# VectorE copies p's transpose, GpSimd adds two tiles of four in the last entry, and the output scale gets a second bank

**Trace summary.** How to read it: one execution, slowest core, us unless ns; L and a number is a source line. 1 busy time by engine, 2 the same in 40 slices (tenths; PEclk the granted TensorE clock), 3 DMA queues, 4 the chain that set the end, 5 groups by cost and what they waited for, 6 DMA issues and landing times.

```text
span 409.7 us, 6138 instructions
## 1 busy us (share of the span) xinstructions
PE 375.7 (92%) x1982; PEld 198.7 (49%) x1982; DVE 215.1 (53%) x412; ACT 210.6 (51%) x354; POOL 244.4 (60%) x237
## 2 busy tenths in 40 slices
PE   0759989999999999999999999999999999998894
PEld 0645645655554545454545454555554555554331
DVE  5652332256953345365943245465933245366995
ACT  1567976465844334465834344456734344465552
POOL 3351205999789433199899241399899151499022
PEclk9979999999999999999999999999999999999998
DMA  7999995907765353267566253276566445262366
GB/s 238 416 410 411 411 421 158 354 2 258 256 207 207 102 206 107 99 239 276 206 207 218 102 193 142 100 252 225 209 206 208 161 146 187 103 226 103 136 241 239
DMA packets 40957, 87.98 MB, mean 215 GB/s; under 512 B 4698, under 2 KB 5850, under 8 KB 38618
## 3 DMA queue, kind: packets, MB, share of 16 engines
q1 hardware_dynamic: 40922, 87.53, 58.5%
HBM read 53.67 MB, written 33.55 MB: 213 GB/s over the span
## 4 chain that ended last, share of the span: by engine, by line
PE 71%; DMA 9%; POOL 7%; ACT 6%; issue 3%; SPq 1%; DVE 1%; ACTq 1%; POOLq 0%; DVEq 0%
PE ps_m L849 22%; PE ps_pre L998 20%; PE ps_x_T L826 11%; DMA x_rows<-in_L_ffn_weight_dram 9%; PE ps_p_T L835 7%; POOL x_rows L436 6%; PE ps_oscale L996 6%; PE ps_pre L849 2%; ACT scaled L535 2%; ACT scaled L592 2%; PE ps_p_T L843 1%; ACT m_rows L512 1%; PE ps_p_T L858 1%; ACT x_T L509 1%; SPq L311 0%
## 5 line engine op out<-in xcount | busy, mean ns | idle before, releaser
L436 POOL TENSOR_TENSOR x_rows<-x_rows,bias_rows 128x512 f32<-128x512 f32 x128 | 158.0, 1273 | 14.0 <-DMA bias_rows<-in_L_ffn_bias_dram 14.0
L803 DVE TENSOR_TENSOR ps_pre<-ps_pre,scaled 128x512 f32<-128x512 f32 x124 | 86.3, 696 | 141.8 <-ACT scaled L592 113.2
L509 ACT ACTIVATE x_T<-ps_x_T 128x512 f32<-128x512 f32 x128 | 73.9, 597 | 112.4 <-PE ps_x_T L826 98.9
L998 PE MATMUL ps_pre<-m_rows,p_T 128*128 128x512 f32 x256 | 131.3, 593 | 0.3 <-DVE x_rows L794 0.3
L849 PE MATMUL ps_m<-sign_w_T,g_parts 128*128 128x512 fp8e4 x448 | 104.6, 381 | 0.0
L592 ACT ACTIVATE scaled<-ps_oscale 128x512 f32<-128x512 f32 x128 | 76.3, 596 | 25.3 <-PE ps_oscale L996 25.1
L826 PEld LDWEIGHTS ps_x_T<-ident,x_rows 128*128 128x128 f32 x512 | 61.3, 142 | 55.6 <-issue 47.6
L794 DVE TENSOR_TENSOR x_rows<-ps_pre,x_rows 128x512 f32<-128x512 f32 x124 | 85.6, 690 | 3.3
L462 POOL TENSOR_TENSOR g_parts<-g_full,g_parts 128x512 f16<-128x512 f32 x24 | 27.9, 1161 | 88.3 <-ACT g_parts L503 88.3
L826 PE MATMUL ps_x_T<-ident,x_rows 128*128 128x128 f32 x512 | 76.0, 277 | 0.0
L849 PEld LDWEIGHTS ps_m<-sign_w_T,g_parts 128*128 128x128 f16 x448 | 43.7, 98 | 55.6 <-issue 13.3
(11 more groups left out here) (109 smaller groups left out, 166.1 us busy)
## 6 DMA issues: line engine op xcount, KB each, us to landing
x_rows<-in_x_dram SPq DMA_DIRECT2D x32, 1024.0 KB, 5.1
out_dram<-x_rows SPq DMA_DIRECT2D x31, 1024.0 KB, 4.3
x_rows<-in_L_ffn_weight_dram SPq DMA_DIRECT2D x16, 1024.0 KB, 11.0
a_cols<-in_L_cond_A_dram SPq DMA_DIRECT2D x1, 1024.0 KB, 6.1
m_rows<-in_L_cond_B_dram SPq DMA_DIRECT2D x1, 1024.0 KB, 9.0
bias_rows<-in_L_ffn_bias_dram SPq DMA_DIRECT2D x1, 1024.0 KB, 10.5
out_dram<-x_rows SPq DMA_DIRECT2D x4, 256.0 KB, 3.2
out_scale_stack<-p_T SPq DMA_DIRECT2D x9, 32.0 KB
```

Source lines behind the costliest of these rows:

```text
L436: nc.gpsimd.tensor_tensor(xs, xs, biasb[:, q * QW:(q + 1) * QW], ALU.add).then_inc(xbias_ok, 1)
L509: nc.scalar.activation(xT[:, u % XTB], psT[:, u % 2, :].rearrange("p (t n) -> p t n", t=T), ACT.Copy).then_inc(xT_ok, 1)
L803: V.tensor_tensor(to, pre, by, ALU.mult).then_inc(mul_done, 1)
L998: mm(psPre[:, bank(k, s)], pT[:, k.par, t, :], m[:, sl], start=True, stop=True).then_inc(pre_done, 1)
```

**Old kernel.**

| what | value |
|---|---|
| median of 3 runs | 411.36 us |
| the profiled execution: time, span | 411.48 us, 409.7 us |
| TensorE busy | 375.7 us, 92% |
| VectorE busy | 215.1 us, 53% |
| ScalarE busy | 210.6 us, 51% |
| GpSimd busy | 244.4 us, 60% |
| chain that ended last: PE, DMA, POOL, ACT | 71%, 9%, 7%, 6% |
| multiplication on VectorE (L803), mean of one | 696 ns |
| addition of x on VectorE (L794), mean of one | 690 ns |
| addition on GpSimd (L496), mean of one | 1269 ns |

**Reference program.**

```
# x: 8 entries of 512 x 2048, ids: one adapter per entry; A, B: 8 adapters of rank 16
Bx  = einsum('bni,bri->bnr', x, B[ids])
xf  = einsum('bnr,bor->bno', Bx, A[ids])              # 512 x 2048 per entry
routing   = softmax(xf @ gate_w.T)                    # 8 experts
in_scale  = routing @ in_channel_scale
out_scale = routing @ out_channel_scale
out = x + (xf * in_scale) @ sign(weight).T * out_scale + bias
```

**Patch.** VectorE instead of ScalarE copies p's transpose to SBUF, at the head of slot 15 in VectorE's order (the first entry's copy, in the prologue, stays on ScalarE). In the last entry GpSimd adds the tiles t = 0 and t = 2, and the output scale alternates between two PSUM banks, its own and m's; TensorE then waits for ScalarE's copy of two slots before instead of one.

```diff
-        POOL_T = 2
+        POOL_TS = (0, 2)
...
-            return sum(i % T != POOL_T for i in range(s + 1))
+            return sum(i % T not in POOL_TS for i in range(s + 1))
+
+        def pool_tiles(s):
+            return s + 1 - dve_tiles(s)
+
+        def os_bank(ahead, s):
+
+            return psM[:] if not ahead and s % 2 else psOs[:]
...
-                        if t >= POOL_T:
-                            sp.wait_ge(pool_out_ok, q + 1)
+                        sp.wait_ge(pool_out_ok, pool_tiles(T * q + t))
...
-                        s = T * q + POOL_T
-                        pool.wait_ge(mul_done, k.at(UN, s + OSB + 1))
-                        xs = xb[:, k.par, POOL_T, q * QW:(q + 1) * QW]
-                        nc.gpsimd.tensor_tensor(xs, xs, scaled[:, s % OSB], ALU.add).then_inc(pool_out_ok, 1)
+                        for t in POOL_TS:
+                            s = T * q + t
+                            pool.wait_ge(mul_done, k.at(UN, s + OSB + 1))
+                            xs = xb[:, k.par, t, q * QW:(q + 1) * QW]
+                            nc.gpsimd.tensor_tensor(xs, xs, scaled[:, s % OSB], ALU.add).then_inc(pool_out_ok, 1)
...
-            def evac_pr(par, count, psR=psR):
-
-
+            def evac_p(par, count):
                 act.wait_ge(pr_done, count)
                 nc.scalar.activation(pT[:, par], psP[:], ACT.Copy).then_inc(pT_ok, 1)
+
+            def evac_r(par, count, psR=psR):
+                act.wait_ge(pr_done, count)
                 nc.scalar.activation(rT[:, par], psR[0:K2], ACT.Copy).then_inc(rT_ok, 1)
...
                     if ahead and s == PTR:
-                        evac_pr(1 - k.par, k.at(1, 2))
+                        evac_r(1 - k.par, k.at(1, 2))
...
-                    if not ahead and s >= OSB and t == POOL_T:
-                        act.wait_ge(pool_out_ok, q)
+                    if not ahead and s >= OSB and t in POOL_TS:
+                        act.wait_ge(pool_out_ok, pool_tiles(s - OSB))
                     else:
                         act.wait_ge(mul_done, k.at(UN, s + 1))
-                    nc.scalar.activation(scaled[:, s % OSB, :], psOs[:], ACT.Copy).then_inc(oscale_ok, 1)
+                    nc.scalar.activation(scaled[:, s % OSB, :], os_bank(ahead, s), ACT.Copy).then_inc(oscale_ok, 1)
...
                     first, second = SOFT.get(s, ([], [])) if ahead else ([], [])
+                    if ahead and s == PTR:
+
+                        dve.wait_ge(pr_done, k.at(1, 2))
+                        V.tensor_copy(pT[:, 1 - k.par], psP[:]).then_inc(pT_ok, 1)
                     dve.wait_ge(pre_done, k.at(UN, s + 1))
                     dve.wait_ge(oscale_ok, k.at(UN, s + 2))
                     pre, by = psPre[:, bank(k, s)], scaled[:, s % OSB]
-                    to = by if not ahead and t == POOL_T else pre
+                    to = by if not ahead and t in POOL_TS else pre
...
-                        pe.wait_ge(oscale_ok, k.at(UN, s + 1))
-                        mm(psOs[:], rT[:, k.par, t, :], oparts[:, sl], start=True, stop=True).then_inc(os_done, 1)
+                        pe.wait_ge(oscale_ok, k.at(UN, s + 1 if ahead or s < 2 else s))
+                        mm(os_bank(ahead, s), rT[:, k.par, t, :], oparts[:, sl], start=True, stop=True).then_inc(os_done, 1)
```

More of the change, by code:

```diff
@@ L560, in _ @@
             act.wait_ge(ostack_in, 16 * K2 // E)
-            evac_pr(0, 1, psR0)
+            evac_p(0, 1)
+            evac_r(0, 1, psR0)
             for u in (C + 2, C + 3):
@@ L788, in add_tile @@
                     q, t = divmod(s, T)
-                    if not ahead and t == POOL_T:
+                    if not ahead and t in POOL_TS:
                         return
@@ L960, in wait_pre @@
                         pe.wait_ge(out_ok, k.at(UN, OSB + u + 1))
-                    elif u % T == POOL_T:
+                    elif u % T in POOL_TS:
                         pe.wait_ge(mul_done, k.at(UN, OSB + u + 1))
```

**After the run.** New time over old: 1.0093, so slower.

The kernel became slower: 415.43 us (median of 4 runs, 414.18 to 415.69) against 411.34 us (411.3 to 411.4); the ratio is 1.0093, 95% interval 1.0073 to 1.0114. The profiled execution of after took 415.53 us, its span 413.7 us.

What follows compares the result with a forecast made beforehand. VectorE's in-order queue was to delay TensorE at same-adapter transitions, and TensorE's step to pace the last entry: +3.0 us for three transitions, -0.2 for the last entry, sum +2.8, giving 414.1 us, range 412.3 to 415.0.

Steps and rivals of the forecast that it cites:

- TensorE would start about 1.0 us later: Three transitions to the same adapter: p's copy waits behind VectorE's add of slot 14; +3.0 us for the three.
- New adapters: Transitions where a new m is made: m's products cover the copy of p's transpose, so no change expected.
- The last entry's gain: Last entry: VectorE loses four adds of 0.69 us; faster steps give some 1.5 us, only 0.2 net of its late start.
- a late start of 1.3: Last transition: the copy behind VectorE's add makes TensorE start at 386.61 instead of 385.34, +1.3 us.
- TensorE's step of 1.08 us "in all slots": Last entry: with the second bank and GpSimd's eight tiles, every slot takes TensorE's own 1.07 to 1.08 us.
- The way to a faster kernel: ScalarE's lighter load lets VectorE catch up by slot 15: four transitions gain 0.6 us each, 407.5 us; faster by over 0.2%: 0.10.

**Why the prediction was right in direction and too low.**

The change made the kernel slower by 4.1 us, 415.43 us against 411.34 (ratio 1.0093, 1.0073 to 1.0114). Slower was forecast, but with 414.1 us and a range of 412.3 to 415.0.

**The main cause: the copy stands too late in VectorE's order, and TensorE waits for it.** The prediction said that VectorE, one to two slots behind at a transition, would copy p's transpose only after the add of slot 14, so that TensorE would start about 1.0 us later at three of the transitions to an entry with the same adapter and 1.3 us later at the last. The trace shows 0.95 us for each of the three and 1.24 us for the last. With the copy moved alone the kernel took 415.3 us; with the copy left on ScalarE and the rest of the change kept, 409.83 us. Of the changed kernel's 4.12 us (last add against last add in the two traces) the late starts are 4.09; the low clock that followed the last of them adds 1.68, and the last entry's new plan and an earlier start ahead of entry 0 give back some 1.4 and 0.30. With the copy on VectorE but two adds and a multiplication earlier it took 408.68 us, and TensorE's wait ahead of the last entry fell from 1.90 to 0.18 us. So it is neither the engine nor the 0.68 us of the copy, but what stands ahead of it: at the last transition the copy started at 388.43, 2.2 us after the end of the transposes that it waits for (386.19). The Trainium skill's page "TensorE: Matmul & The Clock Gate" (section "Architectural detail: the array is 16× 32×32, not 1× 128×128", on engine queue depths) calls VectorE's queue strictly first in, first out. The trace agrees, as the copy followed the add of slot 14 at 387.82.

**New adapters: right.** No change was expected where m's products cover the copy; entries 2, 4 and 6 started as late against the kernel before as the entry ahead of each, within 0.02 us.

**The last entry's gain: right by its mechanism.** It was expected to win some 1.5 us by TensorE's own step of 1.08 us and by VectorE's shorter queue, against a late start of 1.3. That half of the change alone won 1.41 us.

**The step that failed: TensorE's step of 1.08 us "in all slots" of the last entry.** The prediction took TensorE's full clock for granted. The late copy left TensorE idle for 1.90 us ahead of the last entry, and from 390 to 393 us its granted clock was 0.50, 1.2 instead of 2.4 GHz: the first five slots took 7.08 us instead of 5.40, a cost of 1.68 us that the sum lacked. With eight products whose results nothing reads put into that gap, and all else as in the changed kernel, the clock stayed at 1.00 and the kernel took 413.98 us, beside the 414.1 forecast. With the copy moved alone, without the second bank, the clock fell too (0.55 from 390 to 393 us), and with the last entry's new plan alone it stayed at 1.00 there, so that plan is not what brings it down. The same page of the Trainium skill (Part 1, "What's actually happening") describes the low clock as the resting state, which activity of the array lifts, and its section "A second HAM failure mode" tells of a kernel whose short idle times between groups of products bring the clock down again and again. The trace agrees with both in so far as filling the idle time kept the clock up; in the last entry it fell once.

**The way to a faster kernel** that the prediction named (VectorE caught up in time, 407.5 us) did not come about: VectorE was as far behind as before, its add of slot 14 starting 1.63 us after the end of the transposes at the last transition in both kernels. With the copy placed earlier in VectorE's order the kernel took 408.68 us, so most of that gain was to be had by the order of the program.

**What stays open.** The three gaps of 1.6 us at earlier transitions left the clock at 1.00 in the 4 us around them; why only the last one brought it down was not tried. In the 4 us ahead of those three TensorE was busy for 3.98 to 4.00 us, ahead of the last (383.3 to 387.3) for 3.43; no run changed that. Each kernel has one trace. The changed kernel's lowest run (414.18 us) lies near the sum without the loss of clock, so the clock may not fall in every execution, but no trace of that run exists.

**What to carry to other kernels.**

When an operation moves to an engine that is half idle on average (here VectorE, busy for 53% of the span), look up what stands ahead of it in that engine's order at that moment, and put it where its operand is just ready: two adds and a multiplication earlier turned 415.4 us into 408.7. Judge the parts of a change one by one; here one half won 1.4 us and the other lost more. If a change opens a gap in TensorE's work, give the products after it a term at the lower clock, with a chance of its own: here three gaps of 1.6 us cost nothing by it, and one of 1.9 us cost 1.68.

**What the runs showed of the hardware.**

In the changed kernel a gap of 1.90 us, in a 4 us stretch in which TensorE was busy for 2.10 us, was followed by some 3 us at a granted clock of 0.50; busy for 3.83 us in that stretch, with products that nothing reads, it kept 1.00. A 128x512 f32 copy from PSUM took 0.68 us on VectorE and 0.60 us on ScalarE.
